# Attention scores on three PSUM banks, transposes on one bank in two halves

**Profile.** How to read it: one execution, slowest core, us unless ns; L and a number is a source line. 1 busy time by engine, 2 the same in 40 slices (tenths; PEclk the granted TensorE clock), 3 DMA queues, 4 the chain that set the end, 5 groups by cost and what they waited for, 6 DMA issues and landing times. The chain is left out here.

```text
span 640.4 us, 11188 instructions; the slowest of 8 cores (632.5 to 640.4 us)
## 1 busy us (share of the span) xinstructions
PE 582.6 (91%) x4508; PEld 407.7 (64%) x4508; DVE 396.0 (62%) x710; ACT 332.3 (52%) x563; POOL 195.7 (31%) x165
## 2 busy tenths in 40 slices
PE   5899999977999999989899999798899997988997
PEld 3677777745767666767656564465468873555774
DVE  2655455688577677777157874899957723424454
ACT  3376777835577666775355616300024514555755
POOL 1435778560001000000015524122362103441653
PEclk9899999999899999999899999999989999889999
DMA  8900000002212211120000005000000000200000
GB/s 230 317 5 2 1 1 0 1 10 50 32 31 41 50 29 36 38 34 1 1 2 1 1 2 192 6 1 0 1 3 2 3 3 4 83 1 0 1 1 17
DMA packets 23091, 19.74 MB, mean 31 GB/s; under 512 B 18368, under 2 KB 20160, under 8 KB 22144
## 3 DMA queue, kind: packets, MB, share of 16 engines
q1 hardware_dynamic: 23040, 19.03, 11.5%
HBM read 15.09 MB, written 0.26 MB: 24 GB/s over the span
## 5 line engine op out<-in xcount | busy, mean ns | idle before, releaser
L982 ACT ACTIVATE s_E<-s_E 128x1024 f32<-128x1024 f32 x36 | 38.1, 1059 | 70.5 <-DVE s_E L1051 70.5
L849 PE MATMUL s_s_ps<-s_Kbd,s_Qbd 128*128 128x512 f32 x216 | 61.9, 424 | 9.5 <-DVE s_E L1051 9.5
L1049 DVE TENSOR_REDUCE s_top<-s_s_ps 128x16 f32<-128x1024 f32 x36 | 44.1, 1224 | 36.9 <-PE s_s_ps L849 25.0
L1291 POOL TENSOR_TENSOR s_h<-s_u,s_a 128x512 f32<-128x512 f32 x16 | 20.2, 1283 | 143.7 <-ACT s_u L1260 143.7
L849 PEld LDWEIGHTS s_s_ps<-s_Kbd,s_Qbd 128*128 128x128 f32 x216 | 39.6, 197 | 20.3 <-issue 8.4
L876 PEld LDWEIGHTS s_o_ps<-s_Vbd,s_PT 128*64 128x64 f32 x1152 | 36.7, 138 | 17.6 <-ACT s_PT L1012 13.3
L1051 DVE TENSOR_TENSOR s_E<-s_s_ps,s_top 128x1024 f32<-128x1024 f32 x36 | 44.1, 1224 | 1.2
L876 PE MATMUL s_o_ps<-s_Vbd,s_PT 128*64 128x18 f32 x1152 | 40.3, 213 | 3.8 <-ACT s_PT L1012 3.8
L1012 ACT COPY s_PT<-s_t_ps 128x512 f32<-128x512 f32 x72 | 38.4, 584 | 8.1 <-PE s_t_ps L863 7.9
L863 PE MATMUL s_t_ps<-ident,s_E 128*128 128x128 f32 x288 | 40.8, 287 | 0.0
L2364 ACT ACTIVATE s_share<-s_E 128x128 f32<-128x128 f32 (+7 forms) x8 | 5.5, 693 | 66.3 <-DVE s_E L2492 66.3
(11 more groups left out here) (485 smaller groups left out, 1469.3 us busy)
## 6 DMA issues: line engine op xcount, KB each, us to landing
s_Kbd<-s_K SPq DMA_DIRECT2D x112, 32.0 KB
s_C<-in_ctxT SPq DMA_DIRECT2D x9, 256.0 KB, 2.9
others<-in_xT SPq DMA_DIRECT2D x1, 1792.0 KB, 12.7
s_raw_experts<-in_s_gate SPq DMA_DIRECT2D x1, 1280.0 KB, 9.4
s_raw_experts<-in_s_up SPq DMA_DIRECT2D x1, 1280.0 KB, 12.0
s_raw_experts<-in_s_down SPq DMA_DIRECT2D x1, 1280.0 KB, 6.5
s_w_down<-in_s_down SPq DMA_DIRECT2D x1, 1024.0 KB, 9.9
s_raw_experts<-in_s_gate SPq DMA_DIRECT2D x1, 1024.0 KB, 11.1
```

The lines of the kernel that those rows point to most:

```text
L849: mm = pe.matmul(s_ps[:, b], Qbd[u][:, q, at], Kbd[:, u, k, at], start=(q == 0), stop=(q == k == 1 and not masked))
L982: act.activation(E[:, pr % 2], E[:, pr % 2], ACT.Exp, scale=DH ** -0.5).then_inc(exp_ready, 1)
L1049: dve.tensor_reduce(top[:, e], s, AX_X, ALU.max).then_inc(top_ready, 1)
```

**Old kernel.**

| what | value |
|---|---|
| time, median of 3 runs | 641.37 us (640.11 to 644.7) |
| the profiled execution: its slowest core's span | 640.4 us |
| spans of the 8 cores | 632.5 to 640.4 us |
| mean granted TensorE clock of the cores | 0.981 to 0.996 |
| busy share of the span: PE, DVE, ACT, POOL | 91%, 62%, 52%, 31% |
| L849 scores matmuls on PE | 216 of them, 61.9 us busy, 9.5 us idle before them, released by DVE L1051 |
| L1049 row maximum on DVE | 36 of them, 44.1 us busy |
| L1051 subtraction on DVE | 36 of them, 44.1 us busy |
| L982 exponential on ACT | 36 of them, 38.1 us busy, 70.5 us idle before them, released by DVE L1051 |
| L1012 copies of the transposes on ACT | 72 of them, 38.4 us busy |
| L863 transposes on PE | 288 of them, 40.8 us busy |

**Task.**

```python
x = _layernorm(x + _L0_xattn_ref(ctx_1024, ctx_1024, x, ...), axis=-1)
...
x = _layernorm(x + _L1_xattn_ref(x, ctx_1024, ctx_1024, mask_1x1xSxS2_ik0, ...), axis=-1)

def _L0_xattn_ref(v, k, q, wq, bq, wk, bk, wv, bv, wo, bo):
    qh = _split_heads(q @ wq + bq, B)
    kh = _split_heads(k @ wk + bk, B)
    vh = _split_heads(v @ wv + bv, B)
    logits = jnp.einsum('bhqd,bhkd->bhqk', qh, kh) / jnp.sqrt(jnp.float32(DEPTH))
    weights = jax.nn.softmax(logits, axis=-1)
    attn = jnp.einsum('bhqk,bhkd->bhqd', weights, vh)
    concat = attn.transpose(0, 2, 1, 3).reshape(B, S, D_MODEL)
    return concat @ wo + bo
```

**Change tried.** The scores get three banks, of which pair `p` uses two neighbours: banks 0 and 1 for an even pair, 1 and 2 for an odd one. The scores of the batch that has an outer bank (0 or 2) wait for VectorE's subtraction of pair `p - 2`; those of the batch in the middle bank wait for that of pair `p - 1`, as both did. The transposes have one bank in place of two: the first four go into it, then come one batch's scores, then the second four, which wait for ScalarE's copy of the first four, then the other batch's scores. The order of ScalarE's and VectorE's programs is as it was, and so is the number of instructions of every kind.

```diff
@@ -754,8 +754,8 @@
         share = sb("share", [P, 2, H])
         O = sb("O", [P, 2, D])
         OT = sb("OT", [P, W])
-        s_ps = ps("s_ps", (P, 2, W))
-        t_ps = ps("t_ps", (P, 2, W))
+        s_ps = ps("s_ps", (P, 3, W))
+        t_ps = ps("t_ps")
         o_ps = ps("o_ps")
         ot_ps = ps("ot_ps")
         z0 = ps("z0")
@@ -773,7 +773,7 @@
 
         later_ot, HW = s_ps[:, 0], W // 2
         y_halves = (z0[:, 0:HW], ot_ps[:, 0:HW])
-        norm = Norm(nc, sb, sem, g, y_ready, y_halves, (s_ps[:, 1, 0:HW], t_ps[:, 0, 0:HW]), ps=z0[:],
+        norm = Norm(nc, sb, sem, g, y_ready, y_halves, (s_ps[:, 1, 0:HW], t_ps[:, 0:HW]), ps=z0[:],
                     unscaled=chunk_of(g, chunk_count - 1) if early_q else None)
         block = ctx.enter_context(nc.Block())
         PAIRS = BC // 2
@@ -791,6 +791,13 @@
         def loads(n, u):
 
             return n * 8 + (8 if u else 16)
+
+
+
+        OUTER = (0, 1)
+
+        def pair_banks(pair):
+            return s_ps[:, pair % 2:pair % 2 + 2].rearrange("p a (h s) -> p (a h) s", s=S)
 
         @block.sync
         def _(sp):
@@ -834,35 +841,43 @@
 
         @block.tensor
         def _(pe):
-            def scores(u, pr, n):
+            def batch_scores(u, pr, n, b):
+                at, bank = 2 * pr + b, s_ps[:, pr % 2 + b]
+                for q, k in ((0, 1), (1, 0), (1, 1)):
+                    mm = pe.matmul(bank, Qbd[u][:, q, at], Kbd[:, u, k, at], start=(q == 0), stop=(q == k == 1 and not masked))
+                if masked:
+                    mm = pe.matmul(bank, keys.pick[:], keys.drop[:], start=False, stop=True)
+                return mm
+
+            def scores_first(u, pr, n):
+                pair = n * PAIRS + pr
                 if pr == 0:
                     pe.wait_ge(q_copied, 2 * n + 2)
                     if inside(n, -1):
                         pe.wait_ge(k_spread[u], (loads(n, u) - (0 if u else 16)) * H)
                 if not inside(n, -1):
                     pe.wait_ge(first_spread, 2 * pr + 2)
-                if inside(n, -1) or pr:
-                    pe.wait_ge(e_ready, n * PAIRS + pr)
-                for b in range(2):
-                    at = 2 * pr + b
-                    for q, k in ((0, 1), (1, 0), (1, 1)):
-                        mm = pe.matmul(s_ps[:, b], Qbd[u][:, q, at], Kbd[:, u, k, at], start=(q == 0), stop=(q == k == 1 and not masked))
-                if masked:
-                    for b in range(2):
-                        mm = pe.matmul(s_ps[:, b], keys.pick[:], keys.drop[:], start=False, stop=True)
-                mm.then_inc(s_ready, 1)
-
-            def transposes(pr, n):
-                if chunk_count == 1:
-                    keep_warm(pe, g, z1[:], 5)
-                pe.wait_ge(exp_ready, n * PAIRS + pr + 1)
-                if inside(n, -1) or pr:
-                    pe.wait_ge(pt_copied, (n * PAIRS + pr) * 2)
-                for half in range(2):
-                    for c in range(4):
-                        mm = pe.transpose(t_ps[:, half, c * P:(c + 1) * P],
-                                          E[:, pr % 2, half * 8 + 2 * c:half * 8 + 2 * c + 2, :], ident[:])
-                    mm.then_inc(pt_ready, 1)
+                if pair > 1:
+                    pe.wait_ge(e_ready, pair - 1)
+                batch_scores(u, pr, n, OUTER[pr % 2])
+
+            def scores_second(u, pr, n):
+                pair = n * PAIRS + pr
+                if pair:
+                    pe.wait_ge(e_ready, pair)
+                batch_scores(u, pr, n, 1 - OUTER[pr % 2]).then_inc(s_ready, 1)
+
+            def transposes(pr, n, half):
+                pair = n * PAIRS + pr
+                if half == 0:
+                    if chunk_count == 1:
+                        keep_warm(pe, g, z1[:], 5)
+                    pe.wait_ge(exp_ready, pair + 1)
+                if pair or half:
+                    pe.wait_ge(pt_copied, 2 * pair + half)
+                for c in range(4):
+                    mm = pe.transpose(t_ps[:, c * P:(c + 1) * P], E[:, pr % 2, half * 8 + 2 * c:half * 8 + 2 * c + 2, :], ident[:])
+                mm.then_inc(pt_ready, 1)
 
             def weigh(pr, n, u):
                 if chunk_count == 1:
@@ -926,11 +941,13 @@
 
             def body(n, u):
                 for pr in range(PAIRS):
-                    transposes(pr, n)
-                    if pr < PAIRS - 2:
-                        scores(u, pr + 2, n)
-                    elif inside(n, 1):
-                        scores(1 - u, pr + 2 - PAIRS, n + 1)
+                    ahead = (u, pr + 2, n) if pr < PAIRS - 2 else (1 - u, pr + 2 - PAIRS, n + 1)
+                    transposes(pr, n, 0)
+                    if inside(ahead[2], 0):
+                        scores_first(*ahead)
+                    transposes(pr, n, 1)
+                    if inside(ahead[2], 0):
+                        scores_second(*ahead)
                     beside(pr, n, u)
                     if pr:
                         turn(pr - 1, n)
@@ -945,9 +962,11 @@
             pe.wait_ge(v_copied[0], 4)
             pe.wait_ge(keys.out_copied, 2)
             keep_warm(pe, g, o_ps[:], 12 if early_q else 14)
-            scores(0, 0, 0)
+            scores_first(0, 0, 0)
+            scores_second(0, 0, 0)
             keep_warm(pe, g, o_ps[:], 2)
-            scores(0, 1, 0)
+            scores_first(0, 1, 0)
+            scores_second(0, 1, 0)
             chunks(body)
             project_half(0)
             turn(PAIRS - 1, LAST)
@@ -1009,7 +1028,7 @@
                         act.wait_ge(pt_ready, pair * 2 + half + 1)
                         if half == 0 and (inside(n, -1) or pr):
                             act.wait_ge(o_ready, pair)
-                        act.copy(PT[:, half * 4:half * 4 + 4], t_ps[:, half].rearrange("p (c q) -> p c q", q=P)).then_inc(pt_copied, 1)
+                        act.copy(PT[:, half * 4:half * 4 + 4], t_ps[:].rearrange("p (c q) -> p c q", q=P)).then_inc(pt_copied, 1)
                     if pr < PAIRS - 2:
                         exponentials(pr + 2, n)
                     elif inside(n, 1):
@@ -1043,7 +1062,7 @@
             def shift(pr, n):
 
                 pair, e = n * PAIRS + pr, pr % 2
-                s = s_ps[:].rearrange("p a (h s) -> p (a h) s", s=S)
+                s = pair_banks(pair)
                 dve.wait_ge(s_ready, pair + 1)
 
                 dve.tensor_reduce(top[:, e], s, AX_X, ALU.max).then_inc(top_ready, 1)
```

**Effect.** New time over old: 1.1221, so slower.

The changed kernel takes 720.67 us (median of 4 runs, 719.33 to 721.41) against 642.79 us for the kernel before (4 runs, 640.11 to 644.7). The ratio is 1.1221, with a 95% interval of 1.1189 to 1.1252: 12% slower. The forecast of 703 us had the direction, and the time lies 1.3 us inside the upper end of its range. Of the runs behind all times in this text one, of the kernel with two transpose banks again, was slow (694.44 us, with a granted clock of 0.84 to 0.85 on cores 4 to 7), and the ratios leave it out.

The account below looks back on a forecast made before the run. The prediction took a loop of one pair through TensorE, VectorE and ScalarE to bound stage 2, at about 7.1 us against 5.2. It summed 641 + 57 + 5 = 703 us, range 684 to 722 us.

Parts of the forecast that it names:

- TensorE almost sets the pace before: Stage 2: TensorE busy 18.5 of 20 us at full clock, a pair every 5.2 us; only 9.5 us of waits removable.
- The loop is one pair long: Stage 2: second transposes wait for a copy behind the next pair's exponential; about 7.1 us a pair against 5.2.
- the fifth hand-over: Loop in stage 2: one of five hand-overs between engines, counted at about 0.05 us each.
- the transposes and scores, taken at full clock: TensorE's two loop terms: half of the transposes 0.55 us, half of the scores 0.82; a lower clock might lengthen them.
- ScalarE's other work between exponential and copy: Loop term: ScalarE busy 3.5 us a pair, less the 1.06 us exponential and two copies, leaves about 1.4 us.
- Thirty pairs of stage 2, 57 us: Stage 2: thirty pairs each pay the loop's 1.9 us more, 57 us together.
- 5 us for the rest: Stage 2's last pairs and stage 5's four, where ScalarE also splits weights, may add some 5 us.
- The other side: Scores finish earlier, first-half copy comes in time, loop hides under TensorE; 9.5 us go: 632 us; faster by over 1%: 0.03.

**Why the prediction was right in direction and 18 us short.**

The main cause is a loop that the single transpose bank closes through ScalarE's order. The second four transposes of a pair wait for the first copy of the same pair. ScalarE makes that copy after the exponential of the next pair, and that exponential needs the scores that TensorE puts behind the second transposes of the pair before. The round takes 7.56 us, where a pair took 5.2 us. Two runs show it from two sides. With the transposes' second bank put back (and the scores on two banks again, the order of TensorE's program left) the kernel took 648.7 us. With all of the change left and only ScalarE told to make the first copy before that exponential, it took 650.7 us. The changed kernel takes 720.7 us. Of the 17.7 us between that and the forecast about 13 are rounds of stage 2 that are longer than summed, 3 are the last pairs of stage 2 and stage 5, and nearly 2 are the starting point: 641 us was taken, and 642.79 us was measured beside the changed kernel.

- **TensorE almost sets the pace before.** This held: it was busy 18.5 of 20 us in stage 2, and what the three score banks could remove was small. The prediction put it at 9.5 us at most. The waits ahead of the scores fell from 9.5 to 3.0 us, and with the scores alone put back on two banks the time was 721.9 us, no different. As TensorE now waits for the copy anyway, a wait taken away elsewhere only moves there.
- **The loop is one pair long, 7.1 us a pair.** The prediction added up maximum, subtraction, exponential, ScalarE's other work, first copy, half of the transposes and half of the scores. The mechanism was right; the size was 0.44 us a pair short (7.56 less 7.12 before rounding). Maximum and subtraction with their hand-overs took 2.52 us against 2.56, the copy with its hand-over 0.64 against 0.63, and half of the transposes and scores 1.39 us at full clock against 1.42. With the fifth hand-over, which does not show, these terms were 0.1 us too long in all; the next two were 0.55 us too short.
- **The mis-sized term is the transposes and scores, taken at full clock.** The prediction said that the clock may fall and left it out of the sum. It did fall: the granted clock from 160 to 280 us is 0.84 against 0.99 before, and in 8 of the 30 pairs these two steps took about 2.43 us, the mean being 1.71. That is 0.3 us a pair, 9 to 10 us in all. With five matmuls on constants put ahead of the second transposes the mean was 1.46 us, but they held those transposes up by as much, and the kernel took 718.4 us. So this price is read from the trace, and no run shows it in the whole time.
- **ScalarE's other work between exponential and copy was put at 1.4 us, from its busy share, and measures 1.63 us** (2.69 less the exponential's 1.06). In 7 of 30 pairs ScalarE waits up to 0.84 us for the first four transposes, because TensorE comes late to them, straight from the matmuls that weigh the values. That is 5.1 us over the 30 pairs, and none of it can be read from a busy share. It is 0.17 us a pair; the work without it is 1.46 us. The whole term is 0.23 us a pair short, 7 us in all.
- **Thirty pairs of stage 2, 57 us, and 5 us for the rest.** Stage 2 lost 72.1 us: 2.3 us in each of 30 pairs (7.56 less 5.23) make 70, and the rest lies in its last pairs. Stage 5 lost 6.3 us: its fourth exponential starts 32.5 us after the stage's first GpSimd instruction (640.49 - 607.95), where it was 26.2 us (562.03 - 535.81). The 5 us for both were right in kind and about 3 us small.
- **The other side, 632 us by a copy that comes in time,** would have needed another order of ScalarE's program. With the first copy ahead of the exponential, and all else of the change left, the kernel took 650.7 us, still 1.3% slower than before, so even then there was no gain. Most of what was left lay in stage 5 (a median of 48.7 us over the cores against 44.3), for a reason that no run shows. It is another loss than the 1% of the run that took 648.7 us, which lay in stage 2 (5.38 us a pair against 5.23).

On the order, the Trainium skill ("PSUM — Partial Sum Buffer", section "Engine vs sequencer instructions") says that ScalarE's queue is strictly first in, first out; the trace agrees, as in each of the 30 pairs the first copy comes behind the exponential and what follows it, with under 0.1 us of overlap, even where its transposes were done over 3 us earlier. On the clock, the Trainium skill ("TensorE: Matmul & The Clock Gate", section "HAM oscillation — how this bites in real kernels") tells of a kernel whose short bursts of matmuls are parted by DMA waits of about 3 to 5 us, and says that each burst there starts at half clock. This case agrees where the wait was as long: on the slowest core the eight bursts after 3.0 to 3.2 us of idleness took 2.43 us against 1.39, and the waits in the other rounds were shorter. On core 0 one burst after 3.15 us took 1.40 us, so there it does not.

**What to carry to other kernels.**

Before a double buffer is made single, follow the consumer's program and not only its duration: what stands ahead of the instruction that frees the buffer, and does any of it need what the producer makes after the wait? If so the new wait closes a loop, and its round is summed over all engines in it, though none of them is busy all the time: from 160 to 290 us TensorE was idle for a quarter of the time, VectorE and ScalarE for half. Where the buffer has to be single, the consumer's freeing instruction is put ahead of whatever waits for the producer's next result; here that alone was worth 70 us. And a loop that leaves TensorE idle is summed with some of its steps at half clock, which was 0.3 us of the 7.56 us here.

**What the runs showed of the hardware that was not expected.**

The low clock did not come with every gap. On the slowest core of the changed kernel the eight rounds whose second transposes and scores took 2.43 us each came after TensorE had stood idle for 3.0 to 3.2 us; those after 2.8 us took 1.6 us, and those after 1.2 to 2.7 us took 1.39 us; of the seven with no idle time just ahead one took 1.91 us. This is no rule for a single gap, as the other cores of the same execution show. On core 0 the eight rounds after 2.2 us of idleness took anything from 1.40 to 2.44 us, and one after 3.15 us took 1.40 us. So the length of the gap just ahead does not settle the clock of what follows, and the price of a gap is not in proportion to it. Five matmuls on constants, 1.25 us in each pair, brought the granted clock of the slowest core from 0.84 to 0.93, and not back to the 0.99 of the kernel before.
